# Five of twelve weight-quantisation chunks placed in another stage of an eight-core transformer kernel

## The chip, the cores and the metric

The kernel runs on the 8 cores of one Trainium2 chip. Each core computes two of the sixteen batch entries, 256 tokens in all, and the cores don't talk to each other. The metric is device time in microseconds (us) of the slowest core, as the median of several executions.

## The reference

Four layers, each an attention and a feed-forward part with residual additions. Their activations are small (256 tokens of width 256 to a core); the weights of the feed-forward parts are what is large.

```
x = x + L0_xattn(layernorm(x), ctx); x = x + L0_ffn(layernorm(x))   # 8 experts of 176, softmax top 2, shared 352
x = x + L1_xattn(layernorm(x), ctx); x = x + L1_ffn(layernorm(x))   # 32 experts of 128, shared 256
x = x + L2_xattn(layernorm(x), ctx); x = x + L2_ffn(layernorm(x))   # causal attention; ternary weights
x = x + L3_xattn(layernorm(x), ctx); x = x + L3_ffn(layernorm(x))   # 8 experts of 176, sigmoid top 2, shared 352

def ternary_quant(w_fp32, g=64):          # on w_gate_up (2048 x 256) and w_proj (256 x 1024) of layer 2
    w = w_fp32.astype(bfloat16)
    scale = clip(mean(abs(w in groups of g)), 1e-08)
    w_hat = clip(round(w / scale), -1, 1) * scale
    return w + (w_hat - w)
```

The ternary quantisation depends on weights alone. It has to be complete before the feed-forward part of layer 2 begins, and nothing else says when it is done.

## The kernel before, in words

The stages of one core follow one another: attention A0, experts F0, A1, F1, A2, F2, A3, F3. Each engine has its own hand-written program, and semaphores tie them together, so an engine executes its instructions strictly in the order in which they are written.

**Attention.** `order` writes a list of steps: T and R (transpose the queries, on TensorE, evicted by ScalarE), F (a product whose row maxima VectorE takes, line 957), S (scores, line 1209, exponential on ScalarE, line 626), P (values, line 1224), O (transpose back, normalise). All engines walk the same list and do their share of each step. A1 and A3 are the same kind of attention with the same shapes and the same list; A1 has the quantisation put in between and two mask casts (M), A3 has none. A2 is the causal attention.

**Experts.** F0 has 14 blocks of 128 hidden units, F1 has 34, F3 has 14. For block i TensorE does `gate_up(i)` (12 matmuls, lines 1303 and 1305) and `down(i - 3)` (4 matmuls, line 1340 in F1, 1342 in F0). ScalarE does the SiLU (line 679) and `split_high` (line 555) of the weights four blocks ahead; GpSimd the rest of that split, `split_low` (line 463); VectorE `mul` (line 999) and, in F1, `add(i - 3)` (line 1024, two instructions), in F0 `weigh` (line 1006). `gate_up(i)` waits until `mul(i - 2)` is done.

**The quantisation.** The weights of layer 2 are 12 chunks of 128 x 512. A chunk is these steps: Qa (ScalarE, absolute value, line 595) and Qg (ScalarE, sign, line 597), Qs (TensorE sums the groups of 64, line 1175, and VectorE makes the scale, line 927), Qw (ScalarE, bf16 copy, line 600), Qk (VectorE, lines 932, 934, 936), Qd (two subtractions and additions: by VectorE, lines 940 and 942, where the chunk lies in F0 or F1; by GpSimd, lines 477 and 479, where it lies in A1 or A2), Qo (ScalarE, line 603). Its buffers QA, QW, QU and so on are double, so chunk c waits for steps of chunk c - 2.

Where a chunk lies is set by `TQ_F0, TQ_A1, TQ_F1` (the rest is A2's). In an attention `with_quant` spreads the steps evenly over the list. In F0 and F1 `QUANT_AT` gives the block at which a chunk's Qa stands, and `QUANT_STEPS` how many blocks later the others stand: Qg and Qs 2, Qw and Qk 3, Qd 4, Qo 5. At a block they come behind the block's own work of that engine. In F1 the first possible block is `KEYS2_UNITS[-1] + 3` = 20.

**The loads.** SyncE's queue holds the weight loads WS and WD of the experts and the chunk loads QA (line 350) in one order. Chunk c is loaded in the turn in which SyncE loads the weights of block `step(c - 2) + 3` plus 8, that is, when the engines are at block `step(c - 2) + 3`; it waits for Qw of chunk c - 2, which frees its buffer.

Of the kernel before, what the change touches and what calls it, by code (L numbers as in the profile page):

```python
# [113 lines left out]
N_TQ = (N_GU + 8 * D) // TQ_C  # L114
LOW_BY_DVE = range(4, 6)
H_START, H_EVERY, W_START = 12, 3, 32
TQ_F0, TQ_A1, TQ_F1 = 2, 5, 1
BEFORE_A2 = TQ_F0 + TQ_A1 + TQ_F1
ORDER = {"A0": with_others(with_others(order(2), [("H", i, 0) for i in range(4)] + [("L", 0, 0)] + [("H", i, 0) for i in LOW_BY_DVE],
                                       H_START, H_EVERY), [("W", i, 0) for i in LOW_BY_DVE], W_START, 2),  # L120
# [15 lines left out]
class Experts:  # L136
    def __init__(self, blocks, step, w, stats, route):
# [4 lines left out]
F1 = Experts(NB32, NB8, NB8, 3, 1)  # L142
# [27 lines left out]
KEYS2_UNITS = range(KEYS2_AT + 4, KEYS2_AT + 4 + 3 * UNITS, 3)  # L170
# [13 lines left out]


QUANT_AT = {F0: (range(KEYS1_AT, KEYS1_AT + 2 * TQ_F0, 2), 0),
            F1: (range(KEYS2_UNITS[-1] + 3, KEYS2_UNITS[-1] + 3 + 4 * TQ_F1, 4), TQ_F0 + TQ_A1)}

QUANT_STEPS = (("Qa", 0), ("Qg", 2), ("Qs", 2), ("Qw", 3), ("Qk", 3), ("Qd", 4), ("Qo", 5))

# [1279 lines left out]
```

## Time and profile before

| | us |
|---|---|
| median of 3 runs (355.43 to 369.9) | 356.06 |
| the profiled execution | 355.04 |
| its span on the slowest core (350.7 to 353.3 over the cores) | 353.3 |
| TensorE busy | 313.1 (89%) |
| VectorE busy | 215.1 (61%) |
| ScalarE busy | 171.2 (48%) |
| GpSimd busy | 136.5 (39%) |

The span is the time from the first to the last instruction of a core; 1.7 us of the profiled time lie around it. In the rows further down, PE is TensorE, DVE VectorE, ACT ScalarE, POOL GpSimd and SPq SyncE's queue. Times are us from the span's start. The granted clock is 1.00 at 2.4 GHz and 0.50 at 1.2 GHz.

### The profile page before, as it was taken

The page shows a single profiled execution, that of the slowest core. Times are in us where ns is not written, and L with a number is a line of the kernel's source. Part 1 is how long each engine was busy: PE and PEld are TensorE (multiplying, and loading weights), DVE is VectorE, ACT ScalarE, POOL GpSimd, SP SyncE. Part 2 cuts the span into 40 slices and gives each one's busy share as a digit, 9 for nine tenths or more (in the row PEclk, how much of TensorE's full clock was granted, in tenths as well). Part 3 has the DMA queues.
Part 4 walks back from the last instruction along what each step waited for, and adds up shares of the span by engine and source line. Part 5 has one row for each costly group of instructions (what it writes and reads, how often), then busy time and mean ns, then how long its engine had stood idle before and what let it go on. Part 6 is the DMA issues. An engine that isn't in the chain of part 4 may idle for free.

```text
span 353.3 us, 6298 instructions; the slowest of 8 cores (350.7 to 353.3 us)
## 1 busy us (share of the span) xinstructions
PE 313.1 (89%) x2159; PEld 257.6 (73%) x2159; DVE 215.1 (61%) x540; ACT 171.2 (48%) x357; POOL 136.5 (39%) x157
## 2 busy tenths in 40 slices
PE   6876977999687898999999999796899999798996
PEld 5636966996444487899999996574799655498995
DVE  4657468737798359755458757785544775456232
ACT  3791455521788543344564431796154177452320
POOL 4187025446255325377655552055100200143510
PEclk9996999999699689999999999999699999988999
DMA  6447034750121006556556662110000000025200
GB/s 171 127 106 224 18 90 126 201 164 19 31 61 59 3 0 178 136 135 180 159 154 191 169 189 65 30 32 0 2 1 3 0 2 0 2 62 154 83 18 30
DMA packets 21039, 29.77 MB, mean 84 GB/s; under 512 B 2832, under 2 KB 11408, under 8 KB 20880
## 3 DMA queue, kind: packets, MB, share of 16 engines
q1 hardware_dynamic: 21008, 29.37, 29.9%
q8 instruction: 18, 0.29, 0.4%
q14 instruction: 13, 0.11, 0.1%
HBM read 29.10 MB, written 0.26 MB: 83 GB/s over the span
## 4 chain that ended last, share of the span: by engine, by line
PE 67%; DVE 17%; ACT 7%; issue 5%; POOL 1%; DMA 1%; SPq 0%; DVEq 0%; ACTq 0%
PE B L1303 15%; PE B L1340 8%; PE B L1305 7%; PE B L1342 7%; PE B L1118 5%; PE B L1209 3%; PE B L1224 3%; PE B L1200 3%; DVE QX L957 3%; PE B L1187 2%; PE B L1300 2%; PE B L1255 2%; ACT EX L626 2%; PE B L1315 2%; DVE WL L986 1%
## 5 line engine op out<-in xcount | busy, mean ns | idle before, releaser
L1303 PE MATMUL B<-XT,WH 128*128 128x256 f32 x496 | 110.2, 307 | 1.8 <-DVE AV L999 1.8
L463 POOL TENSOR_TENSOR WL<-WS,WH 128x512 fp32r<-128x512 f32 x60 | 77.3, 1290 | 89.0 <-ACT WH L555 88.5
L1303 PEld LDWEIGHTS B<-XT,WH 128*128 128x128 f32 x496 | 83.9, 198 | 4.3 <-POOL WL L463 1.9
L1305 PE MATMUL B<-XT,WL 128*128 128x256 f32 x248 | 66.5, 289 | 0.0
L679 ACT ACTIVATE SIL<-B 128x256 f32<-128x256 f32 x70 | 26.8, 384 | 79.2 <-PE B L1303 76.3
L999 DVE TENSOR_TENSOR AV<-B,SIL 128x256 f32<-128x256 f32 x70 | 29.6, 422 | 51.8 <-PE B L1303 43.2
L1305 PEld LDWEIGHTS B<-XT,WL 128*128 128x128 f32 x248 | 49.1, 198 | 1.2
L957 DVE TENSOR_REDUCE QX<-B 128x4 fp32r<-128x512 f32 x48 | 31.6, 688 | 14.7 <-PE B L1200 14.2
L555 ACT CAST WH<-WS 128x512 fp32r<-128x512 f32 x62 | 38.2, 616 | 0.0
L1340 PE MATMUL B<-WD,AV 128*128 128x256 f32 x136 | 34.8, 380 | 0.4 <-DVE X L1024 0.2
L1118 PE MATMUL B<-KS_A,IDENTR 128*128 128x512 f32 (+1 forms) x123 | 35.0, 418 | 0.0
L1024 DVE SCALAR_TENSOR_TENSOR X<-B,WGT,X 128x256 f32<-128x256 f32 x64 | 28.0, 478 | 11.1 <-PE B L1340 10.9
L626 ACT ACTIVATE EX<-B 128x512 f32<-128x512 f32 x48 | 29.0, 608 | 7.5 <-PE B L1209 6.4
L417 POOL TENSOR_TENSOR RS<-VE,HALF 128x1 f32<-128x1 f32 x16 | 9.7, 608 | 58.4 <-DVE VE L745 58.4
L1342 PE MATMUL B<-WD,AV 128*128 128x256 f32 x112 | 28.7, 386 | 0.0
L1118 PEld LDWEIGHTS B<-KS_A,IDENTR 128*128 128x128 f32 x123 | 23.9, 213 | 3.6
L1224 PE MATMUL B<-EX,VU_A 128*32 128x128 f32 x384 | 21.6, 299 | 5.0 <-ACT EX L626 4.9
L1340 PEld LDWEIGHTS B<-WD,AV 128*128 128x128 f32 x136 | 23.3, 189 | 3.2 <-issue 1.3
L1187 PE MATMUL B<-IDENT,QX 128*128 128x128 f32 x128 | 20.4, 285 | 5.2 <-DVE QX L918 1.6
L1209 PE MATMUL B<-QXT,KS_A 128*128 128x512 f32 x40 | 21.4, 536 | 1.5 <-DVE QX L957 0.9
L477 POOL TENSOR_TENSOR QS<-QK,QW 128x512 bf16<-128x512 bf16 x9 | 10.5, 1168 | 30.9 <-DVE QK L936 30.9
L1187 PEld LDWEIGHTS B<-IDENT,QX 128*128 128x128 f32 x128 | 15.5, 146 | 9.2 <-issue 3.6
(189 smaller groups left out, 509.5 us busy)
## 6 DMA issues: line engine op xcount, KB each, us to landing
WS<-wb SPq DMA_DIRECT2D x62, 256.0 KB, 3.2
WD<-wb SPq DMA_DIRECT2D x62, 128.0 KB, 3.2
QA<-qw SPq DMA_DIRECT2D x12, 256.0 KB, 2.8
LWRAW<-lw SPq DMA_DIRECT2D x1, 1072.0 KB, 9.6
X<-x SPq DMA_DIRECT2D x2, 128.0 KB, 3.1
out<-X SPq DMA_DIRECT2D x2, 128.0 KB, 1.8
BC<-bias_c SPq DMA_DIRECT2D x1, 128.0 KB, 10.0
CTX<-ctx SPq DMA_DIRECT2D x1, 64.0 KB, 2.2
```

What stands on the lines that cost most here:

```text
L463: nc.gpsimd.tensor_tensor(WL[:, idx % RING], WS[:, idx % RAW], WH[:, idx % RING].bitcast(F32), ALU.subtract).then_inc(S.wlo, 1)
L555: nc.scalar.copy(WH[:, idx % RING], WS[:, idx % RAW]).then_inc(S.whi, 1)
L626: nc.scalar.activation(EX[:, (q0 + s) % 4], B[2 + s % 2][:], ACT.Exp, scale=a.scale).then_inc(S.ex, 1)
L957: nc.vector.tensor_reduce(maxima, of_step, AX, ALU.max).then_inc(S.mx, 1)
L1118: nc.tensor.matmul(bank[:, 0:of.shape[1]], by, of, start=True, stop=True)
L1187: last = nc.tensor.transpose(bank[:, tokens(j)], QX[:, n, tokens(j)].bitcast(F32), IDENT[:])
L1209: last = nc.tensor.matmul(B[2 + s % 2][:], KS1[a.keys][:, n, tokens(s)], QXT2[:, n % 2], start=True, stop=True)
L1224: last = nc.tensor.matmul(B[6 + n % 2][bass.ts(j, STRIP), tokens(s)], values_of, EX[:, (q0 + s) % 4, tokens(j)], start=True, stop=True, sk ...
L1303: last = nc.tensor.matmul(bank[:, 0:T], WH[:, k, at], x, start=first, stop=final)
L1305: nc.tensor.matmul(bank[:, 0:T], WL[:, k, at], x, start=False, stop=False)
L1340: last = nc.tensor.matmul(B[4 + n % 2][:, bass.ts(t, D)], hidden, WD[:, idx % RING], start=True, stop=True)
L1342: last = nc.tensor.matmul(B[6 + t][:, 0:D], hidden, WD[:, idx % RING], start=i == 0, stop=i == f.n - 1)
```

## The change

```diff
-TQ_F0, TQ_A1, TQ_F1 = 2, 5, 1
+TQ_F0, TQ_A1, TQ_F1 = 3, 2, 5
...
-            F1: (range(KEYS2_UNITS[-1] + 3, KEYS2_UNITS[-1] + 3 + 4 * TQ_F1, 4), TQ_F0 + TQ_A1)}
+            F1: (range(KEYS2_UNITS[-1] + 3, KEYS2_UNITS[-1] + 3 + 2 * TQ_F1, 2), TQ_F0 + TQ_A1)}
```

Chunks by stage were 2 in F0, 5 in A1, 1 in F1, 4 in A2; they are 3, 2, 5 and 2. Qa of F1's chunks stands at blocks 20, 22, 24, 26 and 28 instead of at 20 alone, and the last Qo at block 33, the last block of F1. Each of the five chunks that moved from A1 or A2 to F0 or F1 has its Qd on VectorE instead of GpSimd (four of them to F1, one to F0).

VectorE in F1, from block 22 on. AV is `mul`, X is `add`. Before, blocks 22, 23 and 24 had chunk steps and the blocks behind them none; this is what stands there now:

```order
+L927 TENSOR_SCALAR QS<-B 128x512
+L940 TENSOR_TENSOR QS<-QK,QW 128x512
+L942 TENSOR_TENSOR QK<-QW,QS 128x512
+L999 TENSOR_TENSOR AV<-B,SIL 128x256
+L1024 SCALAR_TENSOR_TENSOR X<-B,WGT,X 128x256 x2
+L932 SCALAR_TENSOR_TENSOR QK<-QS,QU 128x512
+L934 TENSOR_TENSOR QK<-QK,QS 128x512
+L936 TENSOR_TENSOR QK<-QK,QG 128x512
+L999 TENSOR_TENSOR AV<-B,SIL 128x256
+L1024 SCALAR_TENSOR_TENSOR X<-B,WGT,X 128x256 x2
```

These are two blocks; the pattern repeats. Every even block from 24 to 30 has three chunk instructions behind its `add`, every odd block from 23 to 31 the three of Qk.

ScalarE in F1, the same blocks. SIL is the SiLU, WH the split four blocks ahead; QU, QG, QW and WQ are the outputs of Qa, Qg, Qw and Qo:

```order
+L595 ACTIVATE QU<-QA 128x512
+L597 ACTIVATE QG<-QA 128x512
+L679 ACTIVATE SIL<-B 128x256
+L555 CAST WH<-WS 128x512
+L600 CAST QW<-QA 128x512
+L603 CAST WQ<-QK 128x512
+L679 ACTIVATE SIL<-B 128x256
+L555 CAST WH<-WS 128x512
```

Two chunk instructions now stand behind each block's WH, ahead of the next block's SIL.

VectorE in A1, the rows up to the O step of the first unit, first before and then now. QX<-B is the row maximum of an F step, RD and ON belong to the O step:

```order
L957 TENSOR_REDUCE QX<-B 128x4
L932 SCALAR_TENSOR_TENSOR QK<-QS,QU 128x512
L934 TENSOR_TENSOR QK<-QK,QS 128x512
L936 TENSOR_TENSOR QK<-QK,QG 128x512
L927 TENSOR_SCALAR QS<-B 128x512
L957 TENSOR_REDUCE QX<-B 128x4 x2
L969 RECIPROCAL RD<-B 128x16
L972 TENSOR_TENSOR ON<-B,RD 128x128
```

```order
L957 TENSOR_REDUCE QX<-B 128x4 x4
L932 SCALAR_TENSOR_TENSOR QK<-QS,QU 128x512
L934 TENSOR_TENSOR QK<-QK,QS 128x512
L936 TENSOR_TENSOR QK<-QK,QG 128x512
L927 TENSOR_SCALAR QS<-B 128x512
L957 TENSOR_REDUCE QX<-B 128x4 x3
L969 RECIPROCAL RD<-B 128x16
L972 TENSOR_TENSOR ON<-B,RD 128x128
```

Seven row maxima now lie around a pair of Qk and Qs where three did.

## Rows read from the trace of the kernel before

**Rows 1.** Busy time by stretch: A1, its last part, F1, A3; columns in the first row.

```profile
core 7: us, PE busy (x) PEld busy (x) DVE busy (x) ACT busy (x) POOL busy (x), PEclk, DMA share, GB/s
...
93.10:126.40 33.30, 27.71 (x204) 15.47 (x204) 23.48 (x54) 24.66 (x46) 13.69 (x12) 0.83 0.14 41
114.00:122.00 8.00, 7.04 (x56) 3.08 (x56) 3.33 (x10) 4.89 (x9) 3.35 (x3) 0.57 0.01 3
...
130.00:212.00 82.00, 80.27 (x552) 74.95 (x551) 54.30 (x137) 38.17 (x86) 48.15 (x47) 0.99 0.59 161
...
283.60:308.10 24.50, 21.87 (x200) 12.42 (x200) 13.98 (x36) 15.74 (x28) 1.39 (x4) 1.00 0.01 1
```

**Rows 2.** Chain of work in A2: start, duration, what.

```profile
233.13 0.69 DVE QK L932
...
234.65 0.68 DVE QS L927
...
235.89 0.69 DVE QK L932
...
238.25 0.68 DVE QS L927
```

**Rows 3.** Chain of work in F1: `down` behind `gate_up` of blocks 23 and 24.

```profile
187.75 0.86 PE B L1340 x4
...
190.03 0.86 PE B L1340 x4
```

**Rows 4.** VectorE in time order, F1 from block 23, idle time and releaser in brackets.

```profile
187.78 0.42 DVE L999 TENSOR_TENSOR AV<-B,SIL 128x256 f32<-128x256 f32 x1 [0.16 <-PE B L1303]
188.65 0.88 DVE L1024 SCALAR_TENSOR_TENSOR X<-B,WGT,X 128x256 f32<-128x256 f32 x2 [0.44 <-PE B L1340]
189.44 0.68 DVE L932 SCALAR_TENSOR_TENSOR QK<-QS,QU 128x512 bf16<-128x512 bf16 x1
...
190.62 1.39 DVE L936 TENSOR_TENSOR QK<-QK,QG 128x512 bf16<-128x512 bf16 x1
191.93 0.41 DVE L999 TENSOR_TENSOR AV<-B,SIL 128x256 f32<-128x256 f32 x1
192.26 0.86 DVE L1024 SCALAR_TENSOR_TENSOR X<-B,WGT,X 128x256 f32<-128x256 f32 x2
193.05 1.13 DVE L940 TENSOR_TENSOR QS<-QK,QW 128x512 bf16<-128x512 bf16 x1
...
194.55 0.42 DVE L999 TENSOR_TENSOR AV<-B,SIL 128x256 f32<-128x256 f32 x1
```

**Rows 5.** VectorE at the end of F1: the last `mul` and the last adds.

```profile
210.65 0.42 DVE L999 TENSOR_TENSOR AV<-B,SIL 128x256 f32<-128x256 f32 x1 [0.55 <-PE B L1303]
...
213.68 1.86 DVE L1024 SCALAR_TENSOR_TENSOR X<-B,WGT,X 128x256 f32<-128x256 f32 x4 [0.31 <-PE B L1340]
```

**Rows 6.** GpSimd in time order, F1.

```profile
190.33 1.40 POOL L463 TENSOR_TENSOR WL<-WS,WH 128x512 fp32r<-128x512 f32 x1 [1.01 <-ACT WH L555]
```

**Rows 7.** VectorE in F0, Qk of the second chunk, in time order.

```profile
64.06 1.41 DVE L932 SCALAR_TENSOR_TENSOR QK<-QS,QU 128x512 bf16<-128x512 bf16 x1
```

**Rows 8.** Chain of work in F0: `down`, with a chunk matmul ahead of the second.

```profile
60.83 0.87 PE B L1342 x4
63.57 0.87 PE B L1342 x4
66.09 0.86 PE B L1342 x4
```

**Rows 9.** SyncE's queue in time order, F1: the chunk load.

```profile
190.19 0.43 SPq L350 DMA_DIRECT2D QA<-qw  x1
```

**Rows 10.** Tile QA: issue to landing of the twelve loads.

```profile
DMA to landing us min/median/max: 2.6/2.8/4.1
```

**Rows 11.** ScalarE in time order, F1, block 24 and after.

```profile
189.36 0.38 ACT L679 ACTIVATE SIL<-B 128x256 f32<-128x256 f32 x1 [0.88 <-PE B L1303]
189.64 0.61 ACT L555 CAST WH<-WS 128x512 fp32r<-128x512 f32 x1
```

## The prediction

> **What bounds the kernel now.** I read the busy time by stretch first. F1, 34 blocks in 82 us, is bound by TensorE: it is busy 80.27 us there, VectorE 54.30, ScalarE 38.17 [rows 1]. The attention A1 is not: from its first S step to its end, 33.3 us, TensorE is busy for 27.71 us, part of that at a granted clock of 0.57, while VectorE and ScalarE carry 23.48 and 24.66 [rows 1]. The same attention without chunks, A3, takes 24.5 us from the same step to the same end [rows 1]. The chain of work in A2 runs twice through a chunk's Qk and Qs on VectorE, 233.13 to 235.33 and 235.89 to 238.93 [rows 2]. So chunks cost time in the attentions. In F1 the chain is TensorE alone, with a `down` every 2.28 us even across the one chunk that lies there [rows 3], though VectorE falls behind in it: `mul` of block 24 starts at 191.93 and that of block 25 at 194.55 [rows 4].
>
> **A1: three chunks leave.** The part from its first S step on takes 33.3 - 24.5 = 8.8 us more than A3's [rows 1], with five chunks, so 1.76 us each and 5.3 us for three. That is my value. From below: the stretch 114 to 122 has TensorE busy for 7.04 us at clock 0.57 [rows 1]; work of that length at full clock takes 7.04 x 0.57 = 4.0, so 3.0 us of the 8.8 may be clock alone and come back whatever the chunks do, and (8.8 - 3.0) x 3/5 = 3.5 us are left. From above: if the two chunks that stay fit into VectorE's room, as 13.98 of 24.5 us in A3 [rows 1] would let them, all 8.8 us go. The start of A1, ahead of the first S, keeps its chunk step and the mask casts; I take nothing there.
>
> **A2: two chunks leave.** It has no twin without chunks. By A1's rate, 2 x 1.76 = 3.5 us. From above, both pairs of Qk and Qs that the chain runs through, 2.2 + 3.0 = 5.2 us [rows 2]; from below only the shorter, 2.2.
>
> **F0: one chunk comes.** Two already lie there. The chain's `down` comes 2.74 us after its predecessor with a chunk matmul between and 2.52 without [rows 8]: 0.2 us for the third. Its load is new: it is released at block 6 and wanted at block 7, about one block later, and lands 2.8 us after issue [rows 10] against 2.52 for a block, less what ScalarE is early. I add 0.3 us and take 0.5 (0.2 to 1.5).
>
> **F1: four chunks come, and this is the large term.** From block 22 to 33 the five chunks lie two blocks apart.
>
> *TensorE* needs 12 x 2.28 us, plus 0.21 for each chunk matmul: 28.4 us, of which 4 x 0.21 = 0.84 are new.
>
> *VectorE.* Back to back a `mul` takes 0.34 us until the next starts and the pair of adds 0.79 (191.93, 192.26, 193.05) [rows 4]: 12 x 1.13 = 13.6. A chunk without disturbance has Qs, 0.61 to the next instruction by its 0.68 [rows 2], Qk, 1.18 for its first two instructions (189.44 to 190.62 [rows 4]) and some 0.36 for the third, and Qd, two as short as that, some 0.8. Together 2.95, for five 14.8. The sum, 28.4 us, is exactly TensorE's. But it is disturbed: line 936 took 1.39 instead of 0.43 while GpSimd ran line 463 from 190.33 on, line 940 1.13 [rows 4, 6], and line 932 1.41 in F0 instead of 0.68 [rows 7]. That is 1.7 us for F1's chunk and 0.7 for the Qk in F0. GpSimd does one such instruction a block, 1.3 to 1.4 us long, so almost every Qk and half of the Qds meet one. I take 1.1 us a chunk, 5.5 for five.
>
> The Trainium skill says of this, in "SBUF — State Buffer", section "SBUF: two separate sides", that VectorE with two inputs from SBUF and GpSimd lock a shared port pair for a whole instruction, and the loser waits. By that alone a burst could meet a full line 463 each time; the trace agrees in kind, and its waits are the disturbances above.
>
> *ScalarE and the load.* Chunks 7, 8 and 9 (the third to fifth of F1) are loaded when the engines are at the block ahead of their Qa. SyncE issued such a load at 190.19, and it takes 2.8 us to land: 193.0 [rows 9, 10]. ScalarE reaches that Qa after SIL and WH of block 24, which start at 189.36 and 189.64, so at 190.2 [rows 11]. It then waits 2.8 us, has 1.0 us for Qa and Qg, and SIL of block 25 starts near 194.0, where it was possible at 191.6 (189.36 + 2.28). `mul` needs it. VectorE is late itself, at 194.55 [rows 4], so the first such wait is hidden behind VectorE's; going on by hand, block by block, with the durations above, VectorE is idle for about 1 us before `mul` 27, 1 us before `mul` 29 and 0.5 before `mul` 31: 2.5 us.
>
> *What gives.* `gate_up(i)` waits only for `mul(i - 2)`; that hid one chunk. At the end it is no help, since A2 waits for the last add. From the last `mul` to the end of the last adds it is 4.9 us now (210.65 to 215.54) [rows 5], and VectorE works 0.42 + 4 x 0.88 = 3.9 of it, so a backlog can fill 1.0 to 1.1 us. Sum for F1: 5.5 + 2.5 + 0.84 - 1.1 = 7.7; I take 7.5. Bounds: 0.84, if all is hidden as it was for the one chunk [rows 3]; and, if each chunk is as costly as the one there: 187.78 to 194.55 [rows 4] are 6.77 us for two blocks, 0.44 of it idle, and with a Qs of 0.61 that is 6.9 against TensorE's 4.78, so 5 x 2.1 + 0.84 - 1.1 = 10.2 us.
>
> **Sum.** 0.5 - 5.3 - 3.5 + 7.5 = -0.8 us. On the profiled execution's 355.04 that is 354.2; the median of the runs is 356.06, 1.0 above it, which gives 355.3.
>
> **Rivals.**
>
> *F1 hides its chunks.* For it: two overlapping chunks in F0 kept VectorE without a pause and the chain's `down` only paid for the matmul [rows 8]; one chunk in F1 cost TensorE nothing else [rows 3]. Against: F0's block is 2.52 us with 0.75 of VectorE's own work, F1's 2.28 with 1.13, and the loads come one block late. It gives 356.06 + 0.2 + 0.84 - 8.8 = 348.3.
>
> *VectorE's queue in F1 costs as much per chunk as the one did.* Place: blocks 23 to 33; price 10.2 us, with 1.0 for F0, against gains of 8.8: +2.4, 358.5. It makes the change slower than before as soon as F1 and F0 together cost more than 8.8 us. For it: the only chunk measured in F1 [rows 4]. Against: once TensorE waits, GpSimd's line 463 comes less often too. With the gains at their lower bounds (3.5 + 2.2) it would be +5.5, 361.6.
>
> *The attentions give back less.* A1's limit is partly its low clock and A2's the S and P steps of TensorE; 3.5 + 2.2 = 5.7 gained against 8.0 lost: +2.3, 358.4. For it: TensorE is busy for 21.87 of 24.5 us even in A3 [rows 1]. Against: the clock fell behind a stretch in which VectorE's chunk work made TensorE wait.
>
> *Every burst waits for a whole line 463.* Then it is 2 x 1.3 = 2.6 us a chunk and 13 for five instead of 5.5, and the time 355.3 + 7.5 = 362.8. Against: the one chunk in F1 met 1.7 us, the Qk in F0 0.7 [rows 4, 7]. The Trainium skill's lock ("SBUF — State Buffer", "SBUF: two separate sides") allows for it.
>
> *TensorE's clock falls in F1.* It is 0.99 there now [rows 1]. With waits of 1 to 2 us in each pair of blocks it might fall to 0.5 for a while, as at 114 to 122. A block at half clock takes 4.6 us, 9.1 for two, against about 6.9 for a pair that VectorE sets: 2.2 more a pair, 4.5 for two of them, and 359.8.
>
> **How the numbers follow.** The forecast 0.45; F1 hides them 0.20; the costly queue 0.14; less gain 0.12; the clock 0.06; whole waits 0.03. The predicted time is the forecast's, 355.3. The forecast's own range is 352 to 358.5. The range that holds 8 in 10 reaches to the rivals on both sides, 349 to 360.5. A difference of 2%, 7.1 us, is about what a measurement of this kernel can tell from no change. Faster by more needs under 348.9: two thirds of the first rival's chance and a little of the forecast with all of A1's 8.8 us, 0.15. Slower by more needs over 363.2: whole waits, or the costly queue or the clock with small gains, 0.08. The rest, 0.77, is within 2%.
>
> **What would show it.** In the profile of the changed kernel: A1 from its first S to its end 28 us instead of 33.3, and no stretch at half clock near its end; F1 longer by 7.5 us, nearly all behind block 24, with lines 932 to 942 at a mean well over their undisturbed 0.68 and 0.43; TensorE's idle time before line 1303 put down to `mul`; ScalarE waiting for QA's loads ahead of line 595 by 2 us or more, three times. The prediction is wrong if `down` in F1 still comes every 2.28 us, if ScalarE does not wait for the loads, or if A1 stays above 31 us.

## The result and the profile after

The changed kernel is slower. Its median over four runs is 380.64 us (370.65 to 385.56), but in three of these some cores of one die ran at a lower clock than the others, and the undisturbed runs alone give a ratio of 1.0445 to the kernel before, 95% interval 1.0369 to 1.052. The profiled execution took 370.65 us against 355.04, its span is 368.9 us against 353.3. Forecast were 355.3 us, between 349 and 360.5.

GpSimd computes roots (line 417), two at the end of each stage, so these instructions mark where a stage ended; of each pair the first is taken, at the end of A1 the second. In the profile after, in GpSimd's time order:

```profile
85.77 0.55 POOL L417 TENSOR_TENSOR RS<-VE,HALF 128x1 f32<-128x1 f32 x1 [2.99 <-DVE VE L745]
...
124.92 0.55 POOL L417 TENSOR_TENSOR RS<-VE,HALF 128x1 f32<-128x1 f32 x1 [6.60 <-DVE VE L745]
...
231.62 0.55 POOL L417 TENSOR_TENSOR RS<-VE,HALF 128x1 f32<-128x1 f32 x1 [5.37 <-DVE VE L745]
...
267.07 0.55 POOL L417 TENSOR_TENSOR RS<-VE,HALF 128x1 f32<-128x1 f32 x1 [8.24 <-DVE VE L745]
```

and the same four before:

```profile
81.27 0.55 POOL L417 TENSOR_TENSOR RS<-VE,HALF 128x1 f32<-128x1 f32 x1 [3.22 <-DVE VE L745]
...
125.39 0.55 POOL L417 TENSOR_TENSOR RS<-VE,HALF 128x1 f32<-128x1 f32 x1 [6.53 <-DVE VE L745]
...
216.48 0.55 POOL L417 TENSOR_TENSOR RS<-VE,HALF 128x1 f32<-128x1 f32 x1 [3.73 <-DVE VE L745]
...
252.21 0.55 POOL L417 TENSOR_TENSOR RS<-VE,HALF 128x1 f32<-128x1 f32 x1 [7.48 <-DVE VE L745]
```

Read as stages (each the difference of two such starts; F0 from the root ahead of it, 33.7 before and 33.5 after), on the slowest core of each kernel, core 7 before and core 5 after:

| us | F0 | A1 | F1 | A2 | sum of the four |
|---|---|---|---|---|---|
| before | 47.5 | 44.1 | 91.1 | 35.7 | 218.5 |
| after | 52.3 | 39.1 | 106.7 | 35.4 | 233.6 |
| difference | +4.7 | -5.0 | +15.6 | -0.3 | +15.1 |
| forecast | +0.5 | -5.3 | +7.5 | -3.5 | -0.8 |

So on these two cores A1 gave what was forecast. F0 and F1 cost far more and A2 gave almost nothing. The list of waits in F1 of the profile after, from 131 to 228 us (engine and line, what it waited for, total us, times, longest) says where to look:

```profile
ACT QU L595 <- DMA QA<-qw: 14.5, 3, 5.2
...
PE B L1303 <- DVE AV L999: 10.9, 8, 2.7
...
DVE AV L999 <- ACT SIL L679: 5.7, 3, 2.1
```

ScalarE stands at Qa for a chunk load three times there, 14.5 us in all; VectorE's `mul` waits for the SiLU that is queued behind, TensorE for `mul`. Over the whole kernel it is four loads, one of them in F0. The tile QA of the profile after:

```profile
who waited for it (us, times):
  ACT QU L595: 18.8, 4
...
DMA to landing us min/median/max: 2.7/4.6/5.8
```

The answer to [rows 10] is the last line: the median from issue to landing rose from 2.8 to 4.6 us, because more of the loads are now made in the middle of the experts' weights. SyncE's queue, ScalarE, GpSimd and VectorE in F1 after, one turn of what repeats, answer to [rows 9], [rows 11] and [rows 4]:

```profile
196.96 0.33 SPq L340 DMA_DIRECT2D WS<-wb  x1
197.33 0.44 SPq L346 DMA_DIRECT2D WD<-wb  x1
197.82 0.43 SPq L350 DMA_DIRECT2D QA<-qw  x1
```

```profile
194.69 0.37 ACT L679 ACTIVATE SIL<-B 128x256 f32<-128x256 f32 x1
194.95 0.61 ACT L555 CAST WH<-WS 128x512 fp32r<-128x512 f32 x1
...
202.44 0.63 ACT L595 ACTIVATE QU<-QA 128x512 bf16<-128x512 f32 x1 [5.04 <-DMA QA<-qw]
202.97 0.62 ACT L597 ACTIVATE QG<-QA 128x512 bf16<-128x512 f32 x1
203.49 0.36 ACT L679 ACTIVATE SIL<-B 128x256 f32<-128x256 f32 x1
```

```profile
195.64 1.30 POOL L463 TENSOR_TENSOR WL<-WS,WH 128x512 fp32r<-128x512 f32 x1 [4.90 <-ACT WH L555]
```

```profile
203.95 0.42 DVE L999 TENSOR_TENSOR AV<-B,SIL 128x256 f32<-128x256 f32 x1 [1.97 <-ACT SIL L679]
```

It is a ring. SIL of block 25 starts at 194.69; line 555 behind it and line 463 behind that follow, until 196.94; SyncE's turn waits for that line 463, issues WS at 196.96, WD and then QA at 197.82; QA lands at about 202.4; Qa and Qg run; only then comes SIL of block 27, at 203.49. One round is 8.8 us for two blocks that take TensorE 4.78 us.

### The profile page after: what moved, and what is told of

It is laid out like the page before. It is cut to its first block, busy times and chain, and to the rows that moved or that the text cites. A ratio compares the mean times of both kernels' runs of the same rounds, so it can differ in the third digit from the quotient of the medians.

```text
span 368.9 us, 6303 instructions; the slowest of 8 cores (362.2 to 368.9 us)
## 1 busy us (share of the span) xinstructions
PE 315.9 (86%) x2159; PEld 257.4 (70%) x2159; DVE 225.5 (61%) x550; ACT 171.8 (47%) x357; POOL 123.3 (33%) x147
## 4 chain that ended last, share of the span: by engine, by line
PE 54%; DVE 20%; ACT 10%; issue 7%; DMA 5%; POOL 2%; SPq 1%; DVEq 0%; ACTq 0%
PE B L1303 9%; PE B L1340 5%; PE B L1342 5%; PE B L1305 5%; PE B L1118 4%; DMA QA<-qw 4%; PE B L1200 3%; PE B L1209 3%; PE B L1224 3%; PE B L1187 3%; PE B L1300 2%; DVE AV L999 2%; PE B L1255 2%; DVE QK L934 2%; DVE QX L957 1%
## 5 line engine op out<-in xcount | busy, mean ns | idle before, releaser
L957 DVE TENSOR_REDUCE QX<-B 128x4 fp32r<-128x512 f32 x48 | 31.5, 688 | 23.7 <-PE B L1200 23.3
L1340 PE MATMUL B<-WD,AV 128*128 128x256 f32 x136 | 35.4, 383 | 1.8 <-DVE X L1024 1.6
L626 ACT ACTIVATE EX<-B 128x512 f32<-128x512 f32 x48 | 29.2, 608 | 12.5 <-PE B L1209 9.7
L1118 PE MATMUL B<-KS_A,IDENTR 128*128 128x512 f32 (+1 forms) x123 | 34.1, 409 | 0.0
L1342 PE MATMUL B<-WD,AV 128*128 128x256 f32 x112 | 29.6, 394 | 0.0
L1340 PEld LDWEIGHTS B<-WD,AV 128*128 128x128 f32 x136 | 23.5, 192 | 5.0 <-DVE AV L999 2.3
L1118 PEld LDWEIGHTS B<-KS_A,IDENTR 128*128 128x128 f32 x123 | 23.1, 205 | 3.6
L1187 PEld LDWEIGHTS B<-IDENT,QX 128*128 128x128 f32 x128 | 15.6, 147 | 8.7 <-issue 5.0
L1342 PEld LDWEIGHTS B<-WD,AV 128*128 128x128 f32 x112 | 20.1, 197 | 1.8
```

What stands on the lines that cost most here:

```text
L957: nc.vector.tensor_reduce(maxima, of_step, AX, ALU.max).then_inc(S.mx, 1)
L1118: nc.tensor.matmul(bank[:, 0:of.shape[1]], by, of, start=True, stop=True)
L1187: last = nc.tensor.transpose(bank[:, tokens(j)], QX[:, n, tokens(j)].bitcast(F32), IDENT[:])
L1340: last = nc.tensor.matmul(B[4 + n % 2][:, bass.ts(t, D)], hidden, WD[:, idx % RING], start=True, stop=True)
L1342: last = nc.tensor.matmul(B[6 + t][:, 0:D], hidden, WD[:, idx % RING], start=i == 0, stop=i == f.n - 1)
```

## Four runs on the cause

### Four buffers for QA

```diff
-        QA = sb("QA", [P, 2, TQ_C])
+        QA = sb("QA", [P, 4, TQ_C])
...
-                ge(sp, S.q_w, c - 1)
+                ge(sp, S.q_w, c - 3)
...
-                for c in range(2, N_TQ):
-                    before = c - 2
+                for c in range(4, N_TQ):
+                    before = c - 4
```

(with one load semaphore a buffer, and chunks 2 and 3 loaded in A0).

> The changed kernel with four QA buffers instead of two, so that a chunk's load is issued four chunks ahead instead of two. Nothing else moves on ScalarE, VectorE or TensorE. Theory of the load (ScalarE stands in its queue for a QA load four times, 4.3 to 5.2 us each, 18.8 us in all): these waits vanish, F0 gives back about 4 us, F1 keeps only what VectorE's queue costs, some 5 us of 15.6; 370.5 goes to 356 to 360. Theory of VectorE's queue (the chunks' VectorE work with GpSimd's line 463 between sets F1's pace): it stays at 365 or above, and ScalarE waits for VectorE instead.

Measured: 359.36 us, ratio 1.0115 (1.0086 to 1.0144). No wait for QA is left in its trace. F0 takes 47.4 us, as before; A1 39.2; F1 98.9; A2 36.6. These are stages of core 0, the slowest. By them the load waits cost 4.9 us in F0 and 7.8 us of F1's 15.6. F1 is 98.9 us on seven of the cores and 99.8 on the eighth; F0 is some 47.4 us on four and some 48.5 on the other four, where seven cores had 47.0 to 47.5 before, so a part of F0's loss, up to 1.4 us, stays on those. The other half of F1's loss is still there, and VectorE's time order shows it working without a pause, 6.1 us from one even block's `mul` to the next (186.70 to 192.81):

```profile
186.70 0.41 DVE L1002 TENSOR_TENSOR AV<-B,SIL 128x256 f32<-128x256 f32 x1
187.03 0.86 DVE L1027 SCALAR_TENSOR_TENSOR X<-B,WGT,X 128x256 f32<-128x256 f32 x2
187.82 0.67 DVE L930 TENSOR_SCALAR QS<-B 128x512 bf16<-128x512 f32 x1
188.42 0.41 DVE L943 TENSOR_TENSOR QS<-QK,QW 128x512 bf16<-128x512 bf16 x1
188.86 0.42 DVE L945 TENSOR_TENSOR QK<-QW,QS 128x512 bf16<-128x512 bf16 x1
189.20 0.42 DVE L1002 TENSOR_TENSOR AV<-B,SIL 128x256 f32<-128x256 f32 x1
189.53 0.87 DVE L1027 SCALAR_TENSOR_TENSOR X<-B,WGT,X 128x256 f32<-128x256 f32 x2
190.32 0.68 DVE L935 SCALAR_TENSOR_TENSOR QK<-QS,QU 128x512 bf16<-128x512 bf16 x1
191.03 1.40 DVE L937 TENSOR_TENSOR QK<-QK,QS 128x512 bf16<-128x512 bf16 x1
192.47 0.42 DVE L939 TENSOR_TENSOR QK<-QK,QG 128x512 bf16<-128x512 bf16 x1
192.81 0.42 DVE L1002 TENSOR_TENSOR AV<-B,SIL 128x256 f32<-128x256 f32 x1
```

One of the six chunk instructions, line 937 here (934 in the other kernels), takes 1.40 instead of 0.42. GpSimd's split (line 466 here) is running then:

```profile
190.80 1.35 POOL L466 TENSOR_TENSOR WL<-WS,WH 128x512 fp32r<-128x512 f32 x1 [0.38 <-ACT WH L558]
```

That is one meeting in this turn, 0.98 us; the fourth of the five chunks has two. What the chunk instructions of F1 take above 0.68 (lines 927 and 932, here 930 and 935) and 0.42 (the others) is 6.1 us in all. The forecast had 2.95 us of work and 1.1 us of waits a chunk.

### F0's part alone

The kernel before with `TQ_F0, TQ_A1, TQ_F1 = 3, 5, 1`.

> Only the F0 part: 3 chunks in F0, 5 in A1, 1 in F1, 3 in A2. Theory of the load: one load wait of 4.3 us in F0 puts about 4 us on the kernel before, less at most 1.8 for the chunk that leaves A2: 358 to 360. If the third chunk in F0 costs its matmul only and the loss of F0 came of something else, it is 354 to 356.

Measured: 358.99 us, ratio 1.0095 (1.0073 to 1.0117). ScalarE waits 5.1 us for one QA load, at block 7 of F0. On its slowest core F0 takes 52.7 us, 5.2 more than before, and A2 with three chunks 34.5, 1.2 less. On the other cores the wait is 3.4 to 4.2 us. With its load early, as with four buffers, the third chunk costs F0 at most 1.4 us.

### F1's part alone

`TQ_F0, TQ_A1, TQ_F1 = 2, 3, 5`, with the changed spacing.

> The changed kernel with F0 left as before: 2 chunks in F0, 3 in A1, 5 in F1, 2 in A2. Theory of the load: F0's 4.5 us come back and a third chunk in A1 costs 1.8, so 370.5 goes to about 367.8, with three load waits in F1 as in the changed kernel. If F0's and F1's losses are one, for instance a late buffer handed on, F1's loss changes too, by more than 2 us.

Measured: 367.38 us, ratio 1.0344 (1.0328 to 1.0359). On core 0: F0 48.4, A1 41.1 with three chunks, F1 105.3, A2 36.3. F1's loss is its own.

### QA ahead of the weights in SyncE's queue

Each turn of the loop issues its QA load first, then WS and WD.

```diff
             for idx in range(RAW, NW):
+                for c in range(2, N_TQ):
+                    ...
+                    if idx == after:
+                        quant_load(c)
                 weights(idx)
...
                 down_weights(idx - DOWN_BEHIND)
```

> The changed kernel with each QA load issued ahead of the WS and WD loads of its turn in SyncE's queue instead of behind them; the buffers stay two. Theory of the load with its size from the queue: the issue comes about 1.8 us earlier and nothing of 384 KB stands ahead, so it lands in 2.7 us instead of 4.6; each of the four waits shrinks from 4.3 to 5.2 us to about 1 us, and the time is 357 to 362. If the landing time is a matter of the contention with the weights' loads wherever QA stands, the waits shrink by 1.8 us only: 363 to 366. Theory of VectorE's queue: 365 or above.

Measured: 360.26 us, ratio 1.014 (1.0123 to 1.0157). The median landing is 3.1 us, and ScalarE waits for QA twice, 2.6 us in all. F1 takes 99.9 us on core 0, the longest of the eight (98.9 to 99.9). A place in a queue, with the buffers left at two, gives back nearly as much as two more buffers. The waits shrank by more than the 1 us apiece left over in the expectation: behind the first wait it is VectorE's Qk that Qa waits for, 2.19 and 2.24 us.

## Four runs on what was left

### VectorE's chunk work taken out of F1

On the kernel with four buffers, for the five chunks in F1:

```diff
+                w = slice(0, 8 if TQ_F0 + TQ_A1 <= c < BEFORE_A2 else TQ_C)
...
-                    link(nc.vector.tensor_tensor(QK[:, k], QK[:, k], QS[:, k], ALU.mult))
+                    link(nc.vector.tensor_tensor(QK[:, k, w], QK[:, k, w], QS[:, k, w], ALU.mult))
```

and so in all six instructions. These chunks are then quantised in 8 of their 512 columns only.

> The kernel with four QA buffers, and VectorE's six chunk instructions cut to 8 of 512 columns for the five chunks in F1, so that these chunks are not quantised; all waits stay. With four buffers F1 still took 7.9 us more than before, and VectorE ran there without a pause, 6.1 us for two blocks. If VectorE's queue is all of that remainder, F1 falls from 98.9 to 91.8 us (0.84 for four chunk matmuls more than before) and the kernel from 359.4 to 351 to 353. If ScalarE's 2.1 us a chunk, or the wait of its Qa for Qk of chunk c - 2, hold it as well, F1 stays at 94 or more and the kernel at 354 or more.

Measured: 350.95 us, ratio 0.99 (0.9868 to 0.9933). F1 falls from 98.9 to 91.4 us. So of F1's 15.6 us, 7.8 were the load, 7.5 VectorE's chunk work, and 0.3 all that ScalarE's and TensorE's share of the four more chunks adds. The four more chunk matmuls had been put at 0.84.

The chunk work lies between the `mul` of block 23 and that of block 33, ten blocks. With four buffers and the work in place these two start at

```profile
182.56 0.43 DVE L1002 TENSOR_TENSOR AV<-B,SIL 128x256 f32<-128x256 f32 x1 [0.17 <-PE B L1306]
...
214.29 0.42 DVE L1002 TENSOR_TENSOR AV<-B,SIL 128x256 f32<-128x256 f32 x1
```

and with the work taken out at

```profile
183.86 0.43 DVE L1003 TENSOR_TENSOR AV<-B,SIL 128x256 f32<-128x256 f32 x1 [0.69 <-PE B L1307]
...
207.58 0.42 DVE L1003 TENSOR_TENSOR AV<-B,SIL 128x256 f32<-128x256 f32 x1 [0.28 <-PE B L1307]
```

That is 31.7 against 23.7 us. Of the 8.0 between them 6.1 are the meetings with GpSimd; the other 1.9 are VectorE's undisturbed work, which ten blocks have no room for.

### The place of the chunk steps in A2

On the kernel with four buffers, one number of `with_quant` for A2 fixed by hand:

```diff
     at = [start + round(j * (len(stages) - 1 - start) / n) for j in range(n)]
+    if second:
+        at[1] = second
...
-         "A2": with_quant(order(2), range(BEFORE_A2, N_TQ), 0), "A3": order(4)}
+         "A2": with_quant(order(2), range(BEFORE_A2, N_TQ), 0, 5), "A3": order(4)}
```

> The kernel with four QA buffers, and in A2 the second group of chunk steps (Qs10 Qw10 Qa11 Qg11) placed ahead of F1.0 and R0 instead of behind R0, where the two-chunk spread had put it. A2 with its following stage took 35.7 to 36.2 us with two chunks, 35.7 with four, and 34 with three (from the roots behind F1 to those behind A2). Theory of the place: ScalarE's Qw, Qa, Qg (1.6 us) stand between the R eviction and the first exponential, and behind a step that waits; moved ahead, A2 takes 34.0 or less and the kernel 357.5. If A2 with few chunks is bound by something else, nothing changes: 359.4.

Measured: 358.14 us, ratio 1.0074 (1.0056 to 1.0093), 1.2 us below the kernel with four buffers alone, though the two intervals overlap. The stage is clear: A2 takes 33.7 us on core 0 instead of 36.6, and 33.6 or 33.7 on all eight cores, where it was 35.7 to 36.6. In the changed kernel ScalarE's time order in A2 reads:

```profile
241.85 0.59 ACT L622 CAST QXT<-B 128x512 fp32r<-128x512 f32 x1 [1.06 <-PE B L1187]
242.34 0.62 ACT L600 CAST QW<-QA 128x512 bf16<-128x512 f32 x1
242.86 0.63 ACT L595 ACTIVATE QU<-QA 128x512 bf16<-128x512 f32 x1
243.39 0.62 ACT L597 ACTIVATE QG<-QA 128x512 bf16<-128x512 f32 x1
244.03 1.28 ACT L626 ACT_TABLE_LOAD   x1
245.32 0.60 ACT L626 ACTIVATE EX<-B 128x512 f32<-128x512 f32 x1
```

The last line is the first exponential, 13.7 us behind the root that ends F1. In the kernel before, with four chunks, the three steps stand ahead of line 622, and it is 12.5 us:

```profile
229.01 0.60 ACT L626 ACTIVATE EX<-B 128x512 f32<-128x512 f32 x1
```

With the steps moved they stand ahead of line 622 again, in time that ScalarE spends waiting for TensorE's transpose anyway, and the first exponential comes after 12.5 us. With two chunks the even spread happened to put them behind it, on the path to the first exponential, and that costs 1.2 us. From the first exponential to the root that ends A2 it is 23.2 us before and 21.75 in the changed kernel: two chunks fewer gave 1.45 us there. The two together are A2's -0.3.

The 2.9 us of core 0 are more than the 1.2 of the place. With four buffers and the steps unmoved the granted clock from 234 to 240 us is 0.72, on all eight cores, and with the steps moved it is 1.00 on all eight. The slowest core of the changed kernel has no such stretch behind its first exponential, so its A2 would gain less by the move than the 2.9.

### Chunks apart from each other in F1

The kernel before, two buffers, with other counts: `2, 4, 3` four blocks apart, and `2, 3, 4` three blocks apart from block 19 on.

> The kernel before (two QA buffers) with 2 chunks in F0, 4 in A1, 3 in F1 and 3 in A2; in F1 four blocks apart, so that each lies alone as the single one did before and its load has five blocks. Theory of load and queue together: F1 costs 2 x 0.21 us more, A1 1.8 and A2 1.5 less: 352 to 353 against 355.1. If any second chunk in F1 costs what the crowded ones did (3.1 us each without load waits), it is 358.

> The kernel before with 2 chunks in F0, 3 in A1, 4 in F1 and 3 in A2; in F1 three blocks apart from block 19 on. VectorE needs 3 x 1.13 + 2.95 + 0.96 = 7.3 us for three blocks with one chunk against TensorE's 7.07, so F1 should cost its 3 x 0.21 us more and about 1 us of queue, and the loads have four blocks. A1 gives 3.5, A2 1.5: 351 to 353. If the loads are still late, ScalarE waits for QA and it is above 355.

Measured: 355.46 us for 2, 4, 3, 3, ratio 1.0007 (0.9998 to 1.0016), and 354.61 us for 2, 3, 4, 3, ratio 0.9983 (0.9973 to 0.9993). No ScalarE wait for a load appears in either. Both times lie above what was expected, by 2.5 and 1.6 us over the upper ends. The stages tell why: with four chunks A1 took 43.3 or 43.4 us on seven cores of the first run, where it took 43.0 on six cores with five chunks, and F1 took 92.6 us with three chunks and 94.7 with four, 1.5 and 3.6 more than with one. So a further chunk in F1 still costs 0.8 to 1.2 us, not the 0.21 of its matmul.

## Three more runs

### The late loads cut to 4 KB

```diff
+                w = 8 if TQ_F0 + TQ_A1 + 2 <= c < BEFORE_A2 or c == 2 else TQ_C
-                sp.dma_start(QA[:, c % 2], qw[:, bass.ts(c, TQ_C)])...
+                sp.dma_start(QA[:, c % 2, 0:w], qw[:, bass.ds(c * TQ_C, w)])...
```

> The changed kernel with the four late loads (chunks 2, 7, 8 and 9) cut to 8 of 512 columns, 4 KB instead of 256 KB, at the same place in SyncE's queue behind WS and WD; these chunks are then partly of older weights. If the 384 KB of WS and WD issued just ahead make the landing long, a load of next to nothing still lands some 4 us after issue and ScalarE's waits stay near 4 us: 366 to 370. If its own 256 KB do, it lands in 2 to 2.5 us, each wait shrinks by some 2.3 us and the kernel takes 360 to 363.

Of these chunks 504 of 512 columns are then not loaded and older weights are used in their place. Measured: 365.8 us, ratio 1.0307 (1.0278 to 1.0336), between the two. On the slowest core of the changed kernel the same three loads of F1 landed 4.40, 4.60 and 4.76 us after their issue; here, by the chain of work:

```profile
189.38 3.56 DMA QA<-qw
...
197.13 3.16 DMA QA<-qw
...
204.49 3.10 DMA QA<-qw
```

So of some 4.6 us, 1.3 are the 256 KB itself; over all eight cores the three loads take 4.2 us in the mean and 3.1 here, 1.1 less. The rest stays for a load of next to nothing. ScalarE still waits 3.5 us each time. How much of that rest is the traffic ahead is shown by the load put ahead of WS and WD, whose median over its twelve loads was 3.1 us for the full 256 KB; a small load with nothing ahead of it was not tried.

### Counts that use what was learnt

> Four QA buffers and three chunks in each of F0, A1, F1 and A2, F1's four blocks apart. From the stages measured so far: F0 as before (the third chunk is free with its load early), A1 2.1 us less than with five, F1 1.6 more, A2 1.5 less: 353.0 against 355.1. If a chunk in F0 is not free beside three in A1, or A1 gives nothing before it has only two, it is 355.

> Four QA buffers, 3 chunks in F0, 2 in A1, 4 in F1 three blocks apart from block 19, 3 in A2. From the stages measured: A1 4.3 us less than before, F1 3.7 more, A2 1.6 less: 352.9 against 355.1. If F1's queue for four chunks grows when the loads come early, since ScalarE then sets no pace, it is 355 or more.

Measured: 353.82 us for three chunks in each stage, ratio 0.9963 (0.9948 to 0.9977), and 354.81 us for 3, 2, 4, 3, ratio 0.9985 (0.9967 to 1.0003). Expected were 353.0 and 352.9; the second missed by 1.9 us, and can't be told from the kernel before. The even placement with four buffers is faster than both kernels, if by 0.4% of the one before. On its slowest core, 2, its stages are F0 48.6, A1 40.8, F1 92.9, A2 34.5.

## Why the prediction was wrong

The forecast for the four stages was -0.8 us and the measurement is +15.1. The difference is 4.2 us in F0, 8.1 in F1, 3.2 in A2 and 0.3 in A1. F1's 8.1 are 5.3 of the load and 2.6 of VectorE's queue, and 0.2 because a sum of 7.7 was taken as 7.5. The signs that the prediction named came (A1 28 us from its first S, three waits for QA of over 2 us, TensorE waiting for `mul`); it is the sizes of these terms that failed.

**A1: right on the slowest cores, in part by luck.** Forecast -5.3, measured -5.0. But the half clock at 114 to 122 in [rows 1], 0.57, is core 7's. In the same stretch core 6 has 0.82 and the other six have 0.99 to 1.00; core 0:

```profile
114.00:122.00 8.00, 4.67 (x58) 2.18 (x58) 3.91 (x11) 5.21 (x10) 3.36 (x3) 1.00 0.01 3
```

On six cores A1 took 43.0 us and not 44.1, and 38.5 to 39.4 over all eight after the change; the median over the cores fell by 4.2. On the slowest core after, this stretch is at 1.00, but the one from 98 to 104 is at 0.50: over the part from the first S on the mean granted clock is 0.85 where it was 0.83. And the rate of 1.76 us a chunk is an average: on most cores A1 took 43.0 us with five chunks, 43.3 with four, 41.0 with three and 38.5 to 39.4 with two. The fifth chunk cost nothing, the other two of the three that left some 2 us each.

**The load: this step failed, in F0 and in F1.** The prediction priced a load by the median landing, "lands 2.8 us after issue". [Rows 10] had a maximum of 4.1 beside it, and the median was made up mostly of loads issued in the attentions, at 2.6 to 2.8. The load of [rows 9] itself, the one that the prediction reasons from, took 4.0 in the kernel before:

```profile
L350 SPq DMA_DIRECT2D QA<-qw x1: 428/428/428, 190.2 to 190.2; - x1
...
DMA to landing us min/median/max: 4.0/4.0/4.0
```

In the changed kernel the loads of chunks 2, 7, 8 and 9 took 4.4 to 4.8 on its slowest core.

In F0 the cover was wrong too. The load was said to be issued one block, 2.52 us, before it is wanted. It was issued 0.6 us before:

```profile
60.82 0.43 SPq L350 DMA_DIRECT2D QA<-qw  x1
```

```profile
65.68 0.63 ACT L595 ACTIVATE QU<-QA 128x512 bf16<-128x512 f32 x1 [4.30 <-DMA QA<-qw]
```

So ScalarE waited 4.3 us where 0.3 were added, and F0 lost 4.7.

In F1 the prediction had no cover in its sum, rightly, and three waits of 2.8 us, 8.4 in all, of which 2.5 were to show as idle VectorE. The waits were 14.5 us and cost 7.8. So about as much was hidden behind VectorE's own work as forecast, 6.7 against 5.9; what was too short is the forecast of the waits. The ring shows the same. Of its 8.8 us the landing is 4.6; with a landing of 2.8 it would be 7.0, and VectorE, which takes 6.1 us for two blocks with a chunk, would be idle for 0.9 in each round: 2.7 in three, near the forecast's 2.5. That is an estimate from these rows. Measured idle times of VectorE before `mul` are 1.62, 1.97 and 2.12 us, and they grow, where 1, 1 and 0.5 were forecast. The other 2.1 of the 7.8 are mostly longer meetings with GpSimd's split, which comes just behind the late SIL: 7.9 us in all instead of 6.1.

**VectorE's queue in F1: the cost of a chunk right, the sum too low.** 2.95 + 1.1 us a chunk were forecast; the run with four buffers shows 6.1 us for two blocks, so 3.85 for the chunk beside 2.26 for the two blocks. But the sum, 5.5 + 0.84 - 1.1 = 5.2, stands against 7.8 with four buffers. It took the undisturbed work as free, because it set five chunks against twelve blocks of TensorE, 28.4 us each. The work lies in ten, and there it is 1.9 us too much; the meetings are 6.1 instead of 5.5. That the forecast sum for F1, 7.5, is nearly the loss that is left without the load is an accident: a queue put too low and a load put far too low.

The Trainium skill, "SBUF — State Buffer", section "SBUF: two separate sides", describes the shared port pair as a lock held for the whole instruction. The rows agree: the chunk instruction that starts 0.2 us behind GpSimd's split of 1.35 us takes 1.40 us and not the 0.42 it needs, and ends 0.3 us behind it.

**A2: failed.** Forecast -3.5, measured -0.3. The step that failed is "By A1's rate, 2 x 1.76 = 3.5 us". Two chunks fewer gave 1.45 us behind the first exponential, and the placement inside A2 took 1.2 back ahead of it. The rate was carried over from A1, and the placement was not looked at, though the order after the change was there to read.

**The rivals.** *F1 hides its chunks* is refuted by F1's 15.6 us. *VectorE's queue costs as much as the one did* put F1 at 10.2 us; its mechanism was half of the loss and its size was not reached. *The attentions give back less* came true in amount: 5.3 us on the slowest cores where 8.8 were forecast and 5.7 were this rival's, though by A2 alone. *Every burst waits for a whole line 463* would be 2.6 us a chunk; the meetings were 1.2. *TensorE's clock falls in F1* came, for some 4 us at the end of it: from 218 to 222 the granted clock is 0.57 on the slowest core. VectorE is busy for 3.97 of these 4.00 us, so it and not TensorE sets the pace there. Cores 0 and 1 have two such stretches and take 106.2 and 106.9 us for F1, where core 3 takes 105.3. With four buffers there is one on core 0, near 209 us. No run separates what the clock alone cost.

## What to carry to other kernels

When a step is put closer to the transfer that feeds it, follow the ring from the transfer's release over its landing to the next release, and compare one round with what the busiest engine needs for the same blocks; the difference is lost in every round. Price a transfer by one that is issued at the same place behind the same traffic, not by the median of all of them; its place in the queue was worth nearly as much here as two more buffers. Set added work against the blocks that it lies in, not against the whole stretch. When work is spread by a formula, look at the place it gives for the new count: three ScalarE instructions in the wrong gap took 1.2 of the 1.45 us that A2 gained. And before a rate is read off the slowest core, look whether its clock is that of the others.

## What the runs showed of the hardware

On the slowest cores a load of 4 KB behind 384 KB of other loads in one queue landed 3.1 to 3.6 us after its issue in F1, one of 256 KB at the same place 4.4 to 4.8; over all eight cores it is 2.0 to 3.7 and 2.9 to 5.1. The Trainium skill, "DMA: Bandwidth & Descriptors", section "Anatomy of one DMA — SWDGE (gpsimd) path", gives some 2.0 us plus the bytes at 436 GB/s for a DMA issued from GpSimd; carried over to these 256 KB, which SyncE issues, that is an estimate of 2.6 us. The shortest landing of the changed kernel's slowest core, 2.7 us, is close to it; the ones behind the weights are 1.8 to 2.2 us above it, and it was they that set the pace.

Why a further chunk in F1 costs 0.8 us though it has four blocks to itself can be read from VectorE's time order in the run with 2, 4, 3, 3:

```profile
187.94 0.42 DVE L999 TENSOR_TENSOR AV<-B,SIL 128x256 f32<-128x256 f32 x1 [0.16 <-PE B L1303]
...
206.90 0.41 DVE L999 TENSOR_TENSOR AV<-B,SIL 128x256 f32<-128x256 f32 x1
...
213.41 0.42 DVE L999 TENSOR_TENSOR AV<-B,SIL 128x256 f32<-128x256 f32 x1
```

These are the `mul` of blocks 23, 31 and 33. The first eight blocks take 18.96 us where the kernel before takes 18.29, 0.3 for each of two chunks. The last two take 6.51 against 4.58: the third chunk's Qk and Qd stand in blocks 31 and 32, and no blocks follow in which VectorE could catch up. Of these 2.6 us the end of F1 takes up some 1.0. That moving this chunk forward would save the rest was not tried.
